# Vision tower on one core: maxima turned in full tiles, values of two head groups in one bank, edge filters behind them

## What was changed

Three things change. The parts of the maxima are turned as 128 columns instead of 24 (the other columns are set to zero once), and v is expanded over all 128 rows of the compressed tile, with zeros in the 64 rows of w_v that belong to q. The values of two head groups are computed one behind the other into the two halves of one bank and turned by one VectorE instruction of 512 columns instead of two of 256. And the edge filters of image i+3 stand behind the values in the third stage of the turn, no longer in the fourth; ScalarE's reading of them moves with them.

```diff
-        top_parts = sb("top_parts", [P, T, PARTS, HALF], BF16)
+        top_parts = sb("top_parts", [P, T, P], BF16)
...
-        ps_o = bank[:, 6, 0:S]
+        ps_o = bank[:, 6, :].rearrange("p (x s) -> p x s", x=2)
...
             def cut_max(n, hf):
                 k = 2 * n + hf + 1
+                cuts = top_parts[:, :, 0:PARTS * HALF].rearrange("p t (c h) -> p t c h", c=PARTS)
...
+            pool.memset(w_v[0:DC, :], 0.0).then_inc(cleared, 1)
+            pool.memset(top_parts[:, :, :], 0.0).then_inc(cleared, 1)
...
@@ scalar
+                if live(i + 3):
+                    both_edges(i + 3)
                 if live(i):
                     copy_max_rows(i, 0)
...
                     exp_second(i - 1, 3)
-                if live(i + 3):
-                    both_edges(i + 3)
                 if live(i - 2):
                     normalize_y(i - 2)
...
@@ vector
-            def turn_values(n, g):
-                c, x = g // 2, g % 2
-                dve.wait_ge(o_done, NG * n + g + 1)
+            def turn_values(n, c):
+                dve.wait_ge(o_done, T * n + c + 1)
                 need(dve, attn_done, T * (n - 1) + c + 1)
-                nc.vector.transpose(u[:, c, x, :, :].rearrange("p q d -> p (q d)"), ps_o).then_inc(o_turned, 1)
+                nc.vector.transpose(u[:, c, :, :, :].rearrange("p x q d -> p (x q d)"),
+                                    ps_o.rearrange("p x s -> p (x s)")).then_inc(o_turned, 1)
...
                 if live(i - 2):
-                    turn_values(i - 2, 3)
+                    turn_values(i - 2, 1)
                     invert(i - 2, 1)
...
-                if live(i - 1):
-                    turn_values(i - 1, 0)
...
                 if live(i - 1):
-                    turn_values(i - 1, 1)
+                    turn_values(i - 1, 0)
                     invert(i - 1, 0)
...
                 if live(i - 1):
-                    turn_values(i - 1, 2)
                     turn_attn(i - 1, 0)
...
@@ tensor
             def filters(n):
-                need(pe, max_hi_done, NG * upto(n - 3))
+                need(pe, max_hi_done, NG * upto(n - 4) + (3 if live(n - 3) else 0))
...
             def expand_v(n):
-                    last = nc.tensor.matmul(ps_v[:, t, :], c_t[DC:2 * DC, t * P:(t + 1) * P], w_v[DC:2 * DC, :],
+                    last = nc.tensor.matmul(ps_v[:, t, :], c_t[:, t * P:(t + 1) * P], w_v[:, :],
...
             def hi_scores(n, g):
+                if g == 3:
+                    need(pe, abs_done, T * upto(n + 3))
...
-            def values(n, g):
+            def values(n, c):
+                if c == 0:
                     pe.wait_ge(v_copied, n + 1)
+                    need(pe, xt_copied, upto(n + 3))
                     need(pe, yt_copied, upto(n - 2))
+                else:
                     need(pe, rest_done, 2 * upto(n + 3))
+                need(pe, o_turned, T * n + c)
+                for x in range(2):
+                    g = 2 * c + x
+                    pe.wait_ge(exp1_done, NG * n + g + 1)
+                    for i in range(G):
+                        nc.tensor.matmul(ps_o[i * VW:(i + 1) * VW, x, :], v_ring[:, n % V_RING, 0, head_of(g, i), :],
+                                         probs[:, g, i, 0:S], start=True, stop=False, skip_group_check=True)
+                    for i in range(G):
+                        last = nc.tensor.matmul(ps_o[i * VW:(i + 1) * VW, x, P:S],
+                                                v_ring[:, n % V_RING, 1, head_of(g, i), :],
+                                                probs[:, g, i, S:S + P], start=False, stop=True,
+                                                skip_group_check=True)
                 last.then_inc(o_done, 1)
...
             def turn_max(n, hf):
-                    last = nc.tensor.transpose(ps_mt[0:PARTS * HALF, t * P:(t + 1) * P],
-                                               top_parts[:, t, :, :].rearrange("p c h -> p (c h)"),
-                                               ident_bf[:, :])
+                    last = nc.tensor.transpose(ps_mt[:, t * P:(t + 1) * P], top_parts[:, t, :], ident_bf[:, :])
...
@@ tensor, one turn
                     lo_scores(i, 0)
                 if live(i - 2):
-                    values(i - 2, 3)
+                    values(i - 2, 1)
...
                     lo_scores(i, 1)
-                if live(i - 1):
-                    values(i - 1, 0)
...
                     lo_scores(i, 2)
                 if live(i - 1):
-                    values(i - 1, 1)
+                    values(i - 1, 0)
+                if live(i + 3):
+                    filters(i + 3)
                 if live(i - 2):
                     project(i - 2)
...
                     lo_scores(i, 3)
-                if live(i - 1):
-                    values(i - 1, 2)
...
-                if live(i + 3):
-                    filters(i + 3)
                 if live(i + 2):
                     expand_qk(i + 2)
```

More of the change, by code:

```diff
@@ L402, in draw_masks @@
             def draw_masks():
-                pool.wait_ge(cleared, 6)
+                pool.wait_ge(cleared, 8)
                 for m in (ident, ident_bf):
@@ L452, in cut_max @@
                 need(pool, mt_done, k - 1)
-                pool.tensor_copy(top_parts[:, :, 0, :], half).then_inc(cut[0], 1)
+                pool.tensor_copy(cuts[:, :, 0, :], half).then_inc(cut[0], 1)
                 pool.wait_ge(cut[0], k)
-                pool.tensor_tensor(top_rest[:, :, :], half, top_parts[:, :, 0, :],
+                pool.tensor_tensor(top_rest[:, :, :], half, cuts[:, :, 0, :],
                                    ALU.subtract).then_inc(cut[1], 1)
                 pool.wait_ge(cut[1], k)
-                pool.tensor_copy(top_parts[:, :, 1, :], top_rest[:, :, :]).then_inc(cut[2], 1)
+                pool.tensor_copy(cuts[:, :, 1, :], top_rest[:, :, :]).then_inc(cut[2], 1)
                 pool.wait_ge(cut[2], k)
-                pool.tensor_tensor(top_parts[:, :, 2, :], top_rest[:, :, :], top_parts[:, :, 1, :],
+                pool.tensor_tensor(cuts[:, :, 2, :], top_rest[:, :, :], cuts[:, :, 1, :],
                                    ALU.subtract).then_inc(cut[3], 1)
@@ L554, in copy_v @@
                 act.wait_ge(ones_set, 1)
-                need(act, o_done, NG * upto(n - V_RING))
+                need(act, o_done, T * upto(n - V_RING))
                 nc.scalar.copy(v_ring[:, n % V_RING, :, :, 0:DK],
@@ L567, in exp_first @@
                 act.wait_ge(k0_done, at + 1)
-                need(act, o_done, at - NG + 1)
+                need(act, o_done, T * (n - 1) + g // 2 + 1)
                 nc.scalar.activation(probs[:, g, :, 0:S], ps_k0, ACT.Exp, scale=SCALE).then_inc(exp0_done, 1)
@@ L702, in max_lo @@
                                         negate=True).then_inc(max_lo_done, 1)
-            def turn_values(n, g):
-                c, x = g // 2, g % 2
-                dve.wait_ge(o_done, NG * n + g + 1)
+            def turn_values(n, c):
+                dve.wait_ge(o_done, T * n + c + 1)
                 need(dve, attn_done, T * (n - 1) + c + 1)
-                nc.vector.transpose(u[:, c, x, :, :].rearrange("p q d -> p (q d)"), ps_o).then_inc(o_turned, 1)
+                nc.vector.transpose(u[:, c, :, :, :].rearrange("p x q d -> p (x q d)"),
+                                    ps_o.rearrange("p x s -> p (x s)")).then_inc(o_turned, 1)
             def invert(n, c):
-                dve.wait_ge(o_turned, NG * n + 2 * c + 2)
+                dve.wait_ge(o_turned, T * n + c + 1)
                 nc.vector.reciprocal(recip[:, c, :, :], u[:, c, :, :, DK]).then_inc(recip_done, 1)
@@ L823, in turn_x @@
                 pe.wait_ge(xn_done, T * (n + 1))
-                need(pe, o_turned, NG * upto(n - 4) + (1 if live(n - 3) else 0))
+                need(pe, o_turned, T * upto(n - 4))
+                need(pe, yt_copied, upto(n - 5))
                 need(pe, rest_done, 2 * n)
@@ L829, in compress @@
                 pe.wait_ge(xt_copied, n + 1)
-                need(pe, o_turned, NG * upto(n - 4) + (2 if live(n - 3) else 0))
+                need(pe, o_turned, T * upto(n - 4) + (1 if live(n - 3) else 0))
                 for c in range(T):
@@ L836, in expand_qk @@
                 pe.wait_ge(c_copied, n + 1)
-                need(pe, o_turned, NG * upto(n - 4) + (3 if live(n - 3) else 0))
                 need(pe, v_copied, upto(n - 1))
@@ L913, in key_scores_second @@
                                  skip_group_check=True).then_inc(k1_done, 1)
-            def values(n, g):
-                at = NG * n + g
-                if g == 0:
+            def values(n, c):
+                if c == 0:
                     pe.wait_ge(v_copied, n + 1)
-                pe.wait_ge(exp1_done, at + 1)
-                need(pe, o_turned, at)
-                if g == 0:
+                    need(pe, xt_copied, upto(n + 3))
                     need(pe, yt_copied, upto(n - 2))
[L923 to L927, removed]
```

(7 more changed lines are left out.)

## The computation

```python
def tok(x, scharr):                       # x: 16 images, 3 x 256 x 256
    gray = einsum('bchw,c->bhw', x, (0.2989, 0.587, 0.114))
    edges = conv(gray, scharr, padding='SAME')        # two 3x3 filters
    return sqrt(square(edges)).sum(axis=1) / 2        # 256 x 256 per image

def attn(x, W_dq, W_uq, W_dkv, W_uk, W_uv, W_o):      # 16 heads of 16, causal
    Q = (x @ W_dq) @ W_uq
    c_kv = x @ W_dkv
    K, V = c_kv @ W_uk, c_kv @ W_uv
    return (softmax(mask(Q K^T / 4)) V) @ W_o

def ffn(x, weight):
    return einsum('bsi,oi->bso', x, sign(weight))

h = tok(x, scharr)
h = h + attn(layernorm(h), ...)
h = h + ffn(layernorm(h), weight)
```

## Where the time went without the edit

| | |
|---|---|
| time, median of 3 runs | 456.09 us (455.96 to 457.25) |
| span of the profiled execution | 455.8 us |
| TensorE (PE) busy | 377.0 us, 83% |
| VectorE (DVE) busy | 260.6 us, 57% |
| ScalarE (ACT) busy | 230.7 us, 51% |
| GpSimd (POOL) busy | 165.7 us, 36% |
| DMA | 74.04 MB, 60.9% of 16 engines' span |
| mean granted TensorE clock | 0.948 |

### Its profile

How to read it: one execution, slowest core, us unless ns; L and a number is a source line. 1 busy time by engine, 2 the same in 40 slices (tenths; PEclk the granted TensorE clock), 3 DMA queues, 4 the chain that set the end, 5 groups by cost and what they waited for, 6 DMA issues and landing times.

```text
span 455.8 us, 9826 instructions
## 1 busy us (share of the span) xinstructions
PE 377.0 (83%) x3593; PEld 267.5 (59%) x3652; DVE 260.6 (57%) x491; ACT 230.7 (51%) x385; POOL 165.7 (36%) x345
## 2 busy tenths in 40 slices
PE   0047665779998999998999999999999998999954
PEld 0023343556666676766676667676767676776642
DVE  1522254446766676667676667676766566576430
ACT  1023432535574656565757465656565655455411
POOL 8422341304443343434353535353534342323110
PEclk9976659889999999999999999999999999999987
DMA  4986495968495959495949695866465525430000
GB/s 126 234 187 166 128 224 163 234 173 209 131 234 168 235 157 243 139 240 158 251 121 240 166 250 130 236 165 206 117 199 132 164 72 164 129 108 26 26 23 23
DMA packets 72184, 74.04 MB, mean 162 GB/s; under 512 B 6378, under 2 KB 65994, under 8 KB 72138
## 3 DMA queue, kind: packets, MB, share of 16 engines
q1 hardware_dynamic: 72138, 73.42, 60.9%
HBM read 51.97 MB, written 21.04 MB: 160 GB/s over the span
## 4 chain that ended last, share of the span: by engine, by line
PE 57%; DMA 16%; issue 7%; DVE 6%; ACT 5%; SPq 4%; POOL 3%; ACTq 0%; POOLq 0%; DVEq 0%
PE bank L806 11%; DMA q_st<-top_rows 8%; PE bank L930 7%; PE bank L817 7%; PE bank L893 4%; PE bank L866 4%; DMA qk_parts<-parts 4%; DVE rest L689 3%; PE bank L832 3%; SPq L310 3%; PE bank L851 3%; PE bank L933 2%; PE bank L799 2%; PE bank L910 2%; PE bank L868 2%
## 5 line engine op out<-in xcount | busy, mean ns | idle before, releaser
L696 DVE TENSOR_REDUCE top<-bank 128x4 f32<-128x1024 f32 x64 | 78.3, 1223 | 69.4 <-PE bank L868 69.4
L569 ACT ACTIVATE probs<-bank 128x1024 f32<-128x1024 f32 x64 | 65.4, 1022 | 28.0 <-PE bank L895 27.3
L817 PE MATMUL bank<-rows,band 102*32 102x256 f32 x512 | 35.7, 426 | 25.4 <-DMA rows<-gray_padded 22.5
L893 PE MATMUL bank<-q_st,k_st 99*128 99x256 bf16 x256 | 46.2, 274 | 10.9 <-DMA q_st<-top_rows 10.6
L866 PE MATMUL bank<-k_st,q_st 96*128 96x256 bf16 x256 | 47.7, 280 | 6.4 <-DMA k_st<-qk_parts 5.2
L689 DVE TENSOR_TENSOR rest<-bank,parts 128x512 f32<-128x512 f32 x32 | 20.6, 686 | 52.5 <-ACT parts L546 52.5
L930 PE MATMUL bank<-probs,v_ring 128*32 128x256 f32 x512 | 41.3, 394 | 9.2 <-DVE rest L689 2.8
L467 POOL TENSOR_TENSOR attn<-u,recip 128x256 f32<-128x256 f32 x32 | 19.8, 619 | 65.4 <-DVE recip L712 65.4
L523 ACT ACTIVATE edge<-bank 128x512 f32<-128x512 f32 x32 | 19.1, 597 | 46.6 <-PE bank L817 46.6
L817 PEld LDWEIGHTS bank<-rows,band 102*32 102x32 f32 x512 | 19.0, 120 | 38.2 <-issue 33.6
L701 DVE TENSOR_REDUCE top<-bank 128x4 f32<-128x512 f32 x64 | 41.2, 644 | 0.0
(11 more groups left out here) (89 smaller groups left out, 735.3 us busy)
## 6 DMA issues: line engine op xcount, KB each, us to landing
x_sb<-in_x SPq DMA_DIRECT2D x16, 768.0 KB, 6.8
rows<-gray_padded SPq DMA_DIRECT2D x48, 256.0 KB
qk_parts<-parts SPq DMA_DIRECT2D x16, 768.0 KB, 4.4
q_st<-qk_parts SPq DMA_DIRECT2D x96, 128.0 KB, 2.9
k_st<-qk_parts SPq DMA_DIRECT2D x96, 128.0 KB, 2.9
gray_padded<-gray SPq DMA_DIRECT2D x16, 258.0 KB, 3.5
out_dram<-z SPq DMA_DIRECT2D x16, 256.0 KB, 2.7
rows<-gray_padded SPq DMA_DIRECT2D x32, 24.0 KB
```

Source lines behind the costliest of these rows:

```text
L569: nc.scalar.activation(probs[:, g, :, 0:S], ps_k0, ACT.Exp, scale=SCALE).then_inc(exp0_done, 1)
L696: nc.vector.tensor_reduce(top[:, 1, g // 2, :, g % 2], ps_hi, AX.X, ALU.max, negate=True).then_inc(max_hi_done, 1)
L817: last = nc.tensor.matmul(ps_edge[b * RB:(b + 1) * RB, t, f, :], band[0:KC, f, :], rows[0:KC, n % 2, t * (P // RB) + b, :], start=True, st ...
L893: nc.tensor.matmul(ps_k0[:, i, :], k[:, hh, 0:P], q[:, hh, :], start=(i == b * two), stop=False, skip_group_check=True)
```

## On the chip

Change in run time: +2.2%.

The changed kernel took 468.1 us in the median of four runs (463.7 to 470.81), the kernel before 456.02 us beside it: a ratio of 1.0222, 95% interval 1.0173 to 1.0271. (The ratio leaves out the slowest run, which lay over 1.5% above the fastest; the medians have it.) The profiled execution took 463.7 us, the fastest of the four, with a span of 461.9 us; its rows therefore account for about half of the loss, 6.1 us of span.

The account below looks back on a forecast made before the run. TensorE was taken to bound the steady part: 0.90 us saved per image, times 16, is 14.4 us; 456.1 - 14.4 + 1.6 for the maxima's transfers = 443.3 us. Predicted 443 us, range 433 to 458.

Parts of the forecast that it names:

- most transfers still land in time: Transfers of the maxima, with work that hid them moved ahead: a charge of 0.1 us per image, 1.6 us in all.
- a transfer of 5.91 us on the chain: The maxima's DMA transfer on the chain of waits, named as what stands against the saving; 5.91 us long.
- a value group of 0.86 us: Between the second turn of the maxima and its reader: a value group, about 0.86 us, moves out of that time.
- The saving, predicted as 0.90 us per image: TensorE time per image: value fillings 0.32, maxima turns 0.20, expansion of v 0.11, values' wait 0.27; sum 0.90 us.
- the two turns of the maxima: The two small TensorE turns of the maxima per image: 0.10 us saved each, 0.20 us together.
- the expansion of v: The four matmuls that expand v: 0.96 us instead of 1.07, a saving of 0.11 us per image.
- the four value groups: Value matmuls: each filling loses 0.16 us; two of four fillings go, saving 0.32 us per image.
- The wait for the rest of the parts: Before the values: 0.27 us per image should go, as ScalarE is free sooner with the filters gone from before the expansion.
- The way to the other side: Behind the first turn, 1.97 + 0.86 us less work: transfer about 1.5 us late per image, 466 us; slower had 0.19.

## Review

### Why the prediction was wrong: the saving was real, and the transfer of the maxima took it back

**The main cause.** The change takes about 1.4 us out of each image: a turn without a wait for the maxima took 22.98 us before, and a turn of the changed kernel, less its waits, 21.54. It takes almost as much out of the stretches of TensorE work that hide two DMA transfers per image, those of the score maxima, and the second scores wait for them instead: 14.0 us between 150 and 362 us, where the kernel before waited 2.0. Over nine steady turns the two cancel, 23.29 against 23.33 us per image. At the end of the run the waits, and a lower clock, cost more than the saving. With the load of x cut to 16 KB and the maxima in ScalarE's own queue, the changed kernel took 438.35 us, 6.7 us (by ratios to the kernel before with its whole load, 0.9638 against 0.9785) less than the kernel before with the same light load. With x whole and the transfers as they were, it was 12 us slower. The own queue alone changed nothing in the kernel before (1.0013); it was not tried there together with the light load.

**The step that failed: "most transfers still land in time", 0.1 us per image.** Measured: (14.0 - 2.0) us over 9.1 turns, 1.3 us per image. The prediction had the right row, a transfer of 5.91 us on the chain, and the right remark, that a value group of 0.86 us leaves the stretch before its reader. It did not subtract one from the other. That transfer had 5.3 us of TensorE work to hide behind, in a turn in which it already cost 0.69 us; nothing was in reserve. By their landings in the traces, the second half's transfers of the nine steady turns took 3.1 to 6.1 us before, and three came late. Afterwards they took 4.4 to 6.5 us (on average 5.3 instead of 4.7), only some 4.0 us of work was left to hide them, and all nine came late. The prediction also counted sixteen images alike. In the profiled run the loss lies where it had no term, 1.6 us in the filling, whose cause is not shown, and 4.3 us at the end.

**Why the transfer is long.** It moves 12 KB. On a quiet DMA, at the end of the run, it took 2.2 us. In the steady part the second half's stands at the end of a burst, gray, x, six operand loads and the gray rows, about 2.6 MB issued within 7 us. The same operand loads took about 2.7 us when issued alone and mostly 5.0 to 6.1 us behind the load of x. A queue of its own hardly shortened it: with x whole it then took 3.0 to 7.9 us in the steady part, on average 4.9, and the kernel 463.94 us. The Trainium skill, "DMA: Bandwidth & Descriptors", section "Issuing engines are not separate DMA queues", says that transfers from all issuing engines run on the same 16 DMA engines and interleave; this run agrees. With less in the burst (light x) the transfer took 4.8 us on average instead of 5.3 (in the kernel before 3.4 instead of 4.7), and the steady turns fell from 23.33 to 22.51 us. With both edits it took 4.2 us, and the waits between 150 and 362 us fell to 3.5 us, from 9.2 with the light load alone; so beside a lighter burst the own queue does seem to help.

**The second wait, at the end.** The first half's maxima land within 2.2 to 2.8 us there, but SyncE issues them behind six operand loads, which wait for the parts. Two turns near the end waited 2.65 and 1.77 us for them (0.68 once, before). Issued by ScalarE they cost 1.5 us in all, and the end fell from 100.2 to 94.0 us; in the kernel before the same edit took it from 95.9 to 94.0. With the light load alone both waits stayed, and so did the loss at the end, 4.5 us. Part of what the end lost is the clock. In both kernels TensorE stood idle alike for the last normalizations (the longest wait is 4.5 us in each), but in the changed kernel the last products ran mostly at 1.2 GHz (the last 22 us, busy times, granted clock; before, then after):

```profile
433.80:455.80 22.00, 11.04 (x32) 7.59 (x32) 4.06 (x10) 3.13 (x6) 1.92 (x5) 0.77 0.07 24
```

```profile
439.90:461.90 22.00, 12.43 (x28) 8.23 (x28) 3.04 (x7) 1.88 (x4) 1.30 (x4) 0.58 0.07 24
```

Why the clock stayed low for longer isn't shown. What it can cost is: two runs of the changed kernel with the maxima in ScalarE's queue, one with x whole and one with the light load, waited 1.5 and 1.7 us for them at the end, and the end took 94.0 us with a granted clock of 0.79 in its last 22 us and 97.7 us with 0.50. How much of the 4.3 us is waits and how much clock isn't separated. Where the other 6 us of the median lie isn't shown, since only the fastest run was profiled.

**The saving, predicted as 0.90 us per image, was larger in work and smaller in time.** Of TensorE's own work the prediction took out 0.63 us, and 1.18 went (22.98 less the values' wait of 0.26 for the rest of the parts is 22.72 before, 21.54 after). Counted from the start of a group to the start of the next, the two turns of the maxima fell by 0.21 us together (0.20 forecast), the expansion of v by 0.09 (0.11 forecast) and the four value groups by 0.46, 3.22 to 2.76 (0.32 forecast). The rest lies in a gap of 0.13 us before the filters and at the passages from one kind of product to the next, which the sum did not have. The wait for the rest of the parts, 0.27 us, went as forecast (2.3 us between 150 and 362 us before, none after). But when no transfer came late, the turn took 22.30 us and not 21.54: the second scores then waited 0.24 us for ScalarE's exponentials and the filters 0.33 us, it seems for VectorE, whose maximum of the scores ended 0.1 us before they began. So as time the saving was about 0.68 us. "TensorEngine Tiling (Array Packing)" of the Trainium skill, "Key Properties", says that a change of the tiling mode drains TensorE; the turn, 0.21 us as 24 columns and 0.11 as 128, agrees.

**The way to the other side that the prediction named came out in time, 466 us, and only partly in mechanism.** It put the loss on the first half's transfer, late by 1.5 us for every image because the filters leave its stretch. In the steady part 12.7 of the 14.0 us of waits were for the second half's. At the end it was the first half's transfers that waited. Putting the filters back did not help: the kernel took 470.86 us, with a new wait of 0.9 us per turn of the filters for VectorE, so it leaves open what the filters' move costs by itself.

### What to carry to other kernels

When a change takes work out of a busy engine, list the transfers that this work hides, and for each subtract the work left between its issue and its reader from the length that the trace shows in that very stretch: 5.9 us behind 4.0 us of work is a wait in every turn, however small the transfer. A small transfer is as long as what it stands behind lets it be (here 12 KB took 2.2 us alone and 4.4 to 6.5 us behind 2.6 MB); move the burst, or the reader, before the cover is spent. One that already shows some tenths of wait has no cover left to give.

### What was not expected of the hardware

A wait can cost more than itself. After TensorE had waited 2.55 us for the maxima in one turn of the changed kernel, the granted clock was about half for the next 3.4 us, and the turn took 25.73 us, against 23.04 and 22.52 of its neighbours; 1.6 us of it is neither work nor wait (stretch, busy times, clock; the wait lies in the first):

```profile
278.00:281.80 3.80, 1.25 (x11) 0.87 (x10) 2.23 (x5) 2.48 (x5) 3.31 (x5) 1.00 0.75 180
281.80:285.20 3.40, 3.40 (x21) 2.31 (x18) 0.66 (x2) 1.51 (x2) 0.00 (x0) 0.51 0.45 134
```

With the maxima in ScalarE's queue and x whole, the same came with waits of 2.14, 2.36 and 3.90 us. It did not follow a wait of 2.65 us near the end of the changed kernel, nor one of 2.30 us in the kernel before with the own queue; both stretches behind them show 1.00. What decides isn't shown.
